# One run-time branch per engine instead of one in every turn: a gated cross-attention and expert block on one core

## The chip, the core and the metric

The kernel runs on one core of a Trainium2 chip. A core has a matrix engine (TensorE, PE), three engines for elementwise work (VectorE or DVE, ScalarE or ACT, GpSimd or POOL) and SyncE (SP), which here only starts DMA transfers. Each engine follows its own stream of instructions, and the streams wait for one another on semaphores. The metric is the time of one execution in microseconds (us), lower is better.

## The reference, cut to what matters

```python
def reference(x, ctx, mask, g_xattn, g_ffn, ...):      # x (32, 56, 512), ctx (32, 1500, 512)
    q = layernorm(x) @ w_q.T                            # 32 heads of 16, 8 key/value groups
    k, v = ctx @ w_k.T, ctx @ w_v.T
    scores = where(mask, q k / 4, finfo.min)            # mask (56, 1500), the same for all 32 batches
    x = x + tanh(g_xattn) * (softmax(scores) @ v) @ w_out.T
    h = layernorm(x)
    gates = softmax([h, modality_ratio] @ gate_w + gate_b)
    top_val, top_idx = top_k(gates, 2); top_val /= sum(top_val)
    for i in range(2):                                  # the experts of a batch: those of its first token
        x = x + tanh(g_ffn) * top_val[..., i] * expert(top_idx[:, 0, i], h)
    return x                                            # expert: 512 -> 512 -> 512 with tanh, gelu or silu
```

The mask marks only keys at the end of the 1500 as seen. When all seen keys lie in one window of 32, one window of context per batch is all that the softmax needs. A mask of another kind needs all 47 windows.

## The kernel before, in words

**Turns.** The 32 batches are worked in 8 groups of four batches (224 rows, two halves of 112). A "turn" is one stretch of the software pipeline: it does the attention of group D ("this"), the expert block of group D-1 ("prev") and the first steps of group D+1 ("next"). The turns are `lead`, `first` (group 0), `mid` for groups 1 to 6, `last` (group 7) and `tail`. The first `mid` turn (`second=True`) also rounds the expert weights. `over_turns` (L120) walks them: lead, first and the second turn are written out, groups 2 to 6 run in a hardware loop (`eng.Fori(2, DUOS - 1)`), last and tail are written out again. PE, ACT, DVE and POOL use it; SP has a loop of its own. Within a turn the order of the work on each engine is fixed by hand, and semaphores with counts tie the engines together (in the loop, counts are registers).

**The flag.** The mask is looked at once, at the start: DVE computes `verdict_i[0, 1]`, which is 1 where one window does not do. PE, ACT, DVE and SP each read it into a register in the lead. In every turn with a "this", each of these four engines then has an `If(flag > 0)` around the general path, a loop over the 47 windows. On SP and ACT it is `general` (L402), on DVE and PE it is written in place (L1293, L1715). With the inputs here the flag is 0, so every such `If` jumps over its body. On PE the jump stands between the attention outputs (`do_output`, L1491) and the transposes of the next group's rows (`turn_x`, L1440, `bank<-ident,xn`). On DVE it stands before `attention_norm` (L1120, `on_all`). On ACT it stands between `normalise` (L744, `xn`) and the second half of the gelu (`up(3, ...)`, L709). On SP it stands before the 16 small transfers that spread the values (`VB<-v_sb`).

**Names in the steps below.** `S0` to `S3` are the score products (L1470), `PT0` to `PT3` the transposes of the probabilities (L1477; each waits for POOL's L624, which divides by the sums), `O0`, `O1` the attention outputs (L1491), `W0`, `W1` the output projection (`w_slots,OT`), `up0` to `up5` and `dn0` to `dn5` the expert products (`hT,w_slots` and `w_slots,act`), all three by the helper at L1461 to L1463. `W0` waits until ACT (L768) and DVE (L1140) have written `OT`.

Of the kernel before, what the change touches and what calls it, by code (L numbers as in the profile page):

```python
# [17 lines left out]
ALU = mybir.AluOpType  # L18
# [10 lines left out]
WIN = 32  # L29
# [33 lines left out]
def flamingo_block(nc, x, ctx_rows, mask, g_attn, g_ffn, wq, wk, wv, wo, gate_w, gate_r, gate_b, w1, b1, w2, b2, out):  # L63
# [4 lines left out]
    DUOS = TOK // (2 * U)  # L68
# [9 lines left out]
    LAST = KEYS - WIN  # L78
# [17 lines left out]
    class Turn:  # L96


        def __init__(self, kind, D, second=False):
            self.kind, self.D, self.second = kind, D, second  # L100
            self.this, self.next, self.prev = (present(k, kind) for k in ("this", "next", "prev"))
# [17 lines left out]

    def over_turns(eng, body):  # L120

        body(Turn("lead", -1))
        body(Turn("first", 0))
        body(Turn("mid", 1, second=True))
        with eng.Fori(2, DUOS - 1) as D:
            body(Turn("mid", D))
        body(Turn("last", DUOS - 1))
        body(Turn("tail", DUOS))

    WINDOWS = KEYS // WIN  # L130
# [7 lines left out]
    with ExitStack() as stack:  # L138
# [66 lines left out]
        verdict = sb("verdict", [1, 16])  # L205
        verdict_i = sb("verdict_i", [1, 2], I32)
# [101 lines left out]
        verdict_ready = sem("verdict_ready")  # L308
# [92 lines left out]

        def general(eng, flag, D, body, after=None):  # L402

            with eng.If(flag > 0):
                with eng.Fori(0, WINDOWS) as c:
                    body(D * (WINDOWS + 1) + c, c * WIN, False)
                body(D * (WINDOWS + 1) + WINDOWS, LAST, True)
                if after is not None:
                    after()

# [6 lines left out]
        def _(sp):  # L417
# [22 lines left out]
            def body(turn, ahead=True):  # L440
                D = turn.D
# [34 lines left out]
                if turn.this:  # L476
                    def window(n, first_key, last):
                        sp.wait_ge(g_pe, n * G_PE + 1)
                        carried(sp)
                        for b in range(NB):  # L480
                            sp.dma_start(g_ctx[WIN * b:WIN * (b + 1), :],
                                         ctx_v[D, b, bass.ds(first_key, WIN), :]).then_inc(g_loaded, 16)

                    general(sp, flag, D, window)
                    if turn.next:
                        spread_context_values()
# [14 lines left out]
            sp.wait_ge(verdict_ready, 1)  # L501
            flag = sp.value_load(verdict_i[0:1, 1:2], min_val=0, max_val=1)
            body(Turn("lead", -1))
            body(Turn("first", 0))
            with sp.Fori(1, DUOS - 2) as D:
                body(Turn("mid", D))
            body(Turn("mid", DUOS - 2), ahead=False)
            body(Turn("last", DUOS - 1), ahead=False)
            body(Turn("tail", DUOS), ahead=False)
            sp.wait_ge(y_stored, 16 * (DUOS + 1) + 1)  # L510
# [3 lines left out]
        def _(pool):  # L514
# [142 lines left out]

            over_turns(pool, body)


        @block.scalar
        def _(sca):
            a = nc.scalar
            sca.dma_start(gw_sb[:], gate_w).then_inc(gate_loaded, 16)
            squared = [0]
# [28 lines left out]

            def body(turn):
                D = turn.D
# [75 lines left out]

                if turn.kind == "lead":
# [4 lines left out]
                    sca.wait_ge(verdict_ready, 1)  # L778
                    flags.append(sca.value_load(verdict_i[0:1, 1:2], min_val=0, max_val=1))
# [12 lines left out]
                    normalise(1)  # L792
                    round_weights(WO + 2, W1, 2)
# [97 lines left out]

            flags = []
            over_turns(sca, body)


        @block.vector
        def _(dve):
            v = nc.vector
# [16 lines left out]
            norm_steps = [0]  # L915
# [38 lines left out]
            for u in range(2):  # L954
# [18 lines left out]
                                        ALU.add, ALU.max))  # L973
            v.tensor_scalar(verdict_i[:, 1:2], verdict[:, 6:7], 0.0, None, ALU.is_gt).then_inc(verdict_ready, 1)
            dve.wait_ge(alive_turned, 1)
# [33 lines left out]
            start = dve.value_load(verdict_i[0:1, 0:1], min_val=0, max_val=LAST)  # L1009
            flag = dve.value_load(verdict_i[0:1, 1:2], min_val=0, max_val=1)  # L1010

# [25 lines left out]
            def body(turn):  # L1037
# [208 lines left out]
                if turn.this:  # L1246
# [45 lines left out]

                    with dve.If(flag > 0):  # L1293
                        v.memset(g_top[:], -3e38)
# [118 lines left out]

            GATE_STEPS = 20
            over_turns(dve, body)


        @block.tensor
        def _(pe):
# [84 lines left out]

            def body(turn):
                D = turn.D
# [108 lines left out]

                if turn.kind == "lead":
                    find_window()
# [7 lines left out]
                    do_grams("gram_o", WO, 1)  # L1625
                    pe.wait_ge(verdict_ready, 1)
                    flags.append(pe.value_load(verdict_i[0:1, 1:2], min_val=0, max_val=1))
                    turn_context()
# [67 lines left out]
                if turn.this:  # L1696
# [77 lines left out]

            flags = []
            over_turns(pe, body)


# [42 lines left out]
```

## Time and profile before

| | us |
|---|---|
| median of 3 runs (lowest, highest) | 467.68 (467.14, 468.98) |
| the profiled execution | 471.9 |
| its span, first to last instruction | 470.1 |
| TensorE busy in the span | 434.6 (92%) |
| VectorE, ScalarE, GpSimd busy | 326.6, 250.5, 187.9 |
| mean granted TensorE clock | 0.985 of full speed |

All times in rows are microseconds from the start of the span. "Idle before <-releaser" tells how long an engine stood still ahead of an instruction and what ended that; the word "issue" stands there when the trace shows no other engine for which it waited. A turn of the loop takes 52.2 us.

### The profile page before, as it was taken

What the parts mean: (1) busy time and instruction counts of PE and PEld (TensorE: products, weight loads), DVE (VectorE), ACT (ScalarE), POOL (GpSimd) and SP (SyncE); (2) the same over time, 40 slices, a digit from 0 to 9 for tenths busy, and PEclk for the clock granted to TensorE, in tenths of its full rate; (3) what the DMA queues carried; (4) which work ended last, traced back from release to release, by engine and by line L of the source; (5) the groups of instructions that cost most, each with busy time, mean ns of one, the idle gap of its engine ahead of it and who ended that gap; (6) DMA issues with size and microseconds to landing.
All of it is one profiled execution on the core that took longest, in us unless ns stands there. A gap on an engine that the chain in (4) does not pass through costs nothing.

```text
span 470.1 us, 9940 instructions
## 1 busy us (share of the span) xinstructions
PE 434.6 (92%) x3437; PEld 354.9 (75%) x3437; DVE 326.6 (69%) x821; ACT 250.5 (53%) x477; POOL 187.9 (40%) x276
## 2 busy tenths in 40 slices
PE   2776799899998999999999999999999999899997
PEld 1775499796797769896799669885899669765974
DVE  6665859599894756676595947586695759485584
ACT  4573655993468415870468424970488326633440
POOL 7313122204760336505750535405840547055260
PEclk9999799899999999999999999999999999899999
DMA  8698010100032002210031003100020002000101
GB/s 282 232 352 210 7 40 24 45 7 1 0 103 48 4 0 62 65 22 0 1 100 45 2 0 96 48 5 0 1 78 7 1 0 80 3 1 1 41 1 39
DMA packets 19684, 24.18 MB, mean 51 GB/s; under 512 B 12120, under 2 KB 12344, under 8 KB 19112
## 3 DMA queue, kind: packets, MB, share of 16 engines
q1 hardware_dynamic: 19192, 17.22, 13.5%
q10 hardware_dynamic: 432, 6.30, 3.5%
q8 instruction: 21, 0.34, 0.4%
q14 instruction: 39, 0.32, 0.2%
HBM read 19.31 MB, written 3.67 MB: 49 GB/s over the span
## 4 chain that ended last, share of the span: by engine, by line
PE 67%; issue 11%; POOL 10%; DVE 6%; ACT 3%; DMA 1%; POOLq 0%; DVEq 0%; ACTq 0%
PE bank L1461 18%; PE bank L1462 18%; PE bank L1463 18%; PE bank L1470 2%; POOL probs L624 2%; POOL b_sum L617 2%; PE bank L1440 2%; PE bank L1491 2%; PE bank L1477 2%; POOL b_part L611 2%; PE bank L1449 2%; POOL y L601 1%; DVE ln_st L910 1%; POOL ln_r L646 1%; ACT w_slots L680 1%
## 5 line engine op out<-in xcount | busy, mean ns | idle before, releaser
L1461 PE MATMUL bank<-hT,w_slots 128*128 128x224 f16 x384 | 100.6, 262 | 2.1 <-issue 2.1
L1462 PE MATMUL bank<-hT,w_slots 128*128 128x224 f16 x384 | 100.6, 262 | 0.1
L1463 PE MATMUL bank<-hT,w_slots 128*128 128x224 f16 x384 | 100.6, 262 | 0.0
L1461 PE MATMUL bank<-w_slots,act 128*112 128x512 f16 x192 | 72.9, 380 | 0.0
L1463 PE MATMUL bank<-w_slots,act 128*112 128x512 f16 x192 | 72.8, 379 | 0.0
L1462 PE MATMUL bank<-w_slots,act 128*112 128x512 f16 x192 | 72.8, 379 | 0.0
L883 ACT ACTIVATE h<-x,ln_r 112x512 f32<-112x512 f32 x16 | 13.0, 814 | 98.5 <-POOL ln_r L648 98.5
L611 POOL TENSOR_TENSOR b_sum<-b_sb,coef 112x512 f32<-112x512 f32 x15 | 15.6, 1039 | 111.3 <-DVE coef L1088 111.3
L624 POOL TENSOR_TENSOR probs<-probs,sum_rec 112x512 f32<-112x512 f32 x32 | 32.6, 1048 | 46.0 <-DVE sum_rec L1054 46.0
L1461 PEld LDWEIGHTS bank<-hT,w_slots 128*128 128x128 f16 x384 | 39.3, 102 | 2.8 <-issue 2.5
L617 POOL TENSOR_TENSOR b_sum<-b_sum,b_part 112x512 f32<-112x512 f32 x30 | 40.1, 1338 | 2.4
L1462 PEld LDWEIGHTS bank<-hT,w_slots 128*128 128x128 f16 x384 | 38.0, 99 | 0.6 <-issue 0.3
L1463 PEld LDWEIGHTS bank<-hT,w_slots 128*128 128x128 f16 x384 | 38.0, 99 | 0.3
L1463 PEld LDWEIGHTS bank<-w_slots,act 128*112 128x112 f16 x192 | 25.0, 130 | 16.5
L709 ACT ACTIVATE act_t<-bank,b_sb,un_up 128x224 f32<-128x224 f32 x64 | 30.8, 531 | 11.6 <-PE bank L1463 11.4
L1069 DVE SCALAR_TENSOR_TENSOR y<-bank,coef_down,y 112x512 f32<-112x512 f32 x32 | 23.8, 747 | 18.9 <-PE bank L1463 18.7
L1461 PEld LDWEIGHTS bank<-w_slots,act 128*112 128x112 f16 x192 | 25.0, 130 | 15.1
L1462 PEld LDWEIGHTS bank<-w_slots,act 128*112 128x112 f16 x192 | 25.0, 130 | 15.1
L700 ACT ACTIVATE probs<-probs 112x512 f32<-112x512 f32 x32 | 20.1, 630 | 27.8 <-DVE probs L1045 27.6
L611 POOL TENSOR_TENSOR b_part<-b_sb,coef 112x512 f32<-112x512 f32 x30 | 33.7, 1122 | 2.4
L1462 PE MATMUL bank<-xnT,w_slots 128*128 128x224 f16 x128 | 33.1, 259 | 0.0
L1463 PE MATMUL bank<-xnT,w_slots 128*128 128x224 f16 x128 | 33.1, 259 | 0.0
(225 smaller groups left out, 1024.8 us busy)
## 6 DMA issues: line engine op xcount, KB each, us to landing
w_slots<-w ACTq DMA_DIRECT2D x2, 3072.0 KB, 11.3
x_sb<-x SPq DMA_DIRECT2D x8, 448.0 KB, 3.7
xr<-x SPq DMA_DIRECT2D x8, 448.0 KB, 5.1
out<-y SPq DMA_DIRECT2D x7, 448.0 KB, 3.2
ctx_sb<-ctx_rows SPq DMA_DIRECT2D x32, 64.0 KB, 3.5
VB<-v_sb SPq DMA_DIRECT2D x128, 4.0 KB, 1.8
w_slots<-wq SPq DMA_DIRECT2D x1, 1024.0 KB, 6.0
w_slots<-wo SPq DMA_DIRECT2D x1, 1024.0 KB, 8.5
```

The costliest lines, as they stand in the source:

```text
L611: g.tensor_tensor((b2_part if e else b2_sum)[:, u, :], b2_sb[:, e, :], coef[:, u, e:e + 1].broadcast_to([U, DM]), ALU.mult).then_inc(b2_st ...
L617: g.tensor_tensor(b2_sum[:, u, :], b2_sum[:, u, :], b2_part[:, u, :], ALU.add).then_inc(b2_step, 1)
L624: g.tensor_tensor(probs[:, b], probs[:, b], sum_rec[:, b, :].unsqueeze(2).broadcast_to([U, HP * J * S, WIN]), ALU.mult).then_inc(probs_sca ...
L700: a.activation(probs[:, b], probs[:, b], ACT.Exp).then_inc(probs_ready, 1)
L709: ins = a.activation(act_t[:, i % 4, m, :], bank[BANK[f"up{i}"]][:, m * 2 * U:(m + 1) * 2 * U], func, bias=bias[:, k:k + 1], scale=unscale)
L883: a.activation(h[:, u, :], x1[:, u, :], ACT.Identity, bias=ln2_r[:, u, 2:3], scale=ln2_r[:, u, 1:2]).then_inc(h_ready, 1)
L1069: v.scalar_tensor_tensor(y[:, u, :], bank[BANK[f"dn{i}"]][0:U, :], coef_down[:, u, e:e + 1], rows[:, u, :], ALU.mult, ALU.add).then_inc(y_ ...
L1440: last = t.transpose(dst[:, k * rows:(k + 1) * rows], src[:, k * P:(k + 1) * P], ident[0:rows, 0:rows])
L1449: last = t.matmul(dst, half, half, start=i == 0, stop=i == n * DM // P - 1)
L1461: t.matmul(dst, left(0), right(0), start=i == 0, stop=False)
L1462: t.matmul(dst, left(0), right(1), start=False, stop=False)
L1463: last = t.matmul(dst, left(1), right(0), start=False, stop=i == len(pairs) - 1)
```

## The change

The mask's flag is turned round (`is_le` instead of `is_gt`: it is now 1 where one window does), and each of PE, ACT, DVE and SP branches on it once, right where it reads it in the lead. The arm that is taken with these inputs stands first. It holds all the rest of the engine's work with every turn written out (`all_turns`): no loop, no `If`, and all semaphore counts are constants. The general path with its loops (`all_turns_general`, turns made with `general=True`) is the `Else` arm. What stood ahead of the flag's reading in the lead is now `body(Turn("lead", -1), opening=True)`. POOL has no branch; its turns are written out too. The order of the computing within a turn does not change.

```diff
-    def over_turns(eng, body):
+    def all_turns(body):
         body(Turn("lead", -1))
         body(Turn("first", 0))
-        body(Turn("mid", 1, second=True))
-        with eng.Fori(2, DUOS - 1) as D:
-            body(Turn("mid", D))
+        for D in range(1, DUOS - 1):
+            body(Turn("mid", D, second=D == 1))
         body(Turn("last", DUOS - 1))
         body(Turn("tail", DUOS))
+    def all_turns_general(eng, body):
...
-        def general(eng, flag, D, body, after=None):
-            with eng.If(flag > 0):
-                with eng.Fori(0, WINDOWS) as c:
-                    body(D * (WINDOWS + 1) + c, c * WIN, False)
-                body(D * (WINDOWS + 1) + WINDOWS, LAST, True)
...
# SP, ACT, DVE and PE, in each turn
-                    general(sca, flags[0], D, window, after)
+                    if turn.general:
+                        all_windows(sca, D, window)
+                        after()
...
-                    with pe.If(flags[0] > 0):
+                    if turn.general:
...
# once per engine, PE's as the example
-            flags = []
-            over_turns(pe, body)
+            body(Turn("lead", -1), opening=True)
+            pe.wait_ge(verdict_ready, 1)
+            one_window = pe.value_load(verdict_i[0:1, 1:2], min_val=0, max_val=1)
+            with pe.If(one_window > 0):
+                all_turns(body)
+            with pe.Else():
+                all_turns_general(pe, body)
```

PE's stream in the turn `first`, before, from the outputs of the attention to the jump over the general path (`g_ctx` and the like are the general path's tiles):

```order
L1491 MATMUL bank<-PT,VB 64x224 x8
L1715 COMPARE_AND_BRANCH
L1719 UNCONDITIONAL_BRANCH
L1719 ISA
L1702 ISA
L1440 MATMUL bank<-ident,g_ctx 128x128 x4
```

The same place in the changed kernel (its helpers stand 29 lines further down):

```order
L1506 MATMUL bank<-ident,probs 128x112 x16
L1615 MATMUL bank<-sq,ones 128x6
L1520 MATMUL bank<-PT,VB 64x224 x8
L1469 MATMUL bank<-ident,xn 128x112 x8
L1620 MATMUL bank<-v_sq,ones 128x1
L1490 MATMUL bank<-w_slots,OT 112x512
```

The outputs are followed at once by the transposes of `xn`; the 48 rows of branches, register steps and general matmuls that lay between them are now in the other arm.

DVE's stream before, at the bottom of the loop over groups 2 to 6 (the compare and branch goes back to the loop's first instruction; what stands behind it is the turn `last`):

```order
L913 BN_AGGR ln_mv<-ln_st 112x2
L373 REGISTER_ALU
L1069 SCALAR_TENSOR_TENSOR y<-bank,coef_down,y 112x512 x2
L373 REGISTER_ALU
L1069 SCALAR_TENSOR_TENSOR y<-bank,coef_down,y 112x512
L125 REGISTER_ALU
L125 COMPARE_AND_BRANCH
L1043 TENSOR_REDUCE top<-bank 112x16
```

The same place in the changed kernel, between two written-out turns:

```order
L937 BN_AGGR ln_mv<-ln_st 112x2
L1093 SCALAR_TENSOR_TENSOR y<-bank,coef_down,y 112x512 x3
L1067 TENSOR_REDUCE top<-bank 112x16
L1069 TENSOR_TENSOR probs<-bank,top 112x512
L1195 SCALAR_TENSOR_TENSOR hT<-bank,hT 128x4x112 x2
```

The register steps and the branch are gone: the first score maximum of a turn (`top`) follows straight on the last `y` of the turn before.

ACT's stream before, from the end of the general path to the gelu's second half:

```order
L844 ACTIVATE probs,g_sq<-probs 112x4x256
L404 UNCONDITIONAL_BRANCH
L709 ACT_TABLE_LOAD
L709 ACTIVATE act_t<-bank,b_sb,un_up 128x224 x2
L716 ACTIVATE act<-act_t,scale 128x448 x2
```

And in the changed kernel's common arm, from the gelu's first half on:

```order
L724 ACT_TABLE_LOAD
L724 ACTIVATE act_t<-bank,b_sb,un_up 128x224 x2
L752 ACTIVATE PT<-bank 128x448 x2
L759 ACTIVATE xn<-x_sb,ln_r 112x512 x2
L724 ACTIVATE act_t<-bank,b_sb,un_up 128x224 x2
L731 ACTIVATE act<-act_t,scale 128x448 x2
```

One load of the activation table serves both halves of the gelu, where a second load stood behind the general path before.

## Rows read from the trace of the kernel before

**Rows 1.** Page part 1: busy us (share of span) xinstructions, by engine

```profile
PE 434.6 (92%) x3437; PEld 354.9 (75%) x3437; DVE 326.6 (69%) x821; ACT 250.5 (53%) x477; POOL 187.9 (40%) x276
```

**Rows 2.** Waits of PE: engine, output, line <- releaser: total us, times, longest

```profile
PE bank L1440 <- issue: 9.2, 3, 4.7
...
PE bank L1477 <- POOL probs L624: 4.3, 11, 0.8
...
PE bank L1461 <- issue: 2.1, 1, 2.1
```

**Rows 3.** Timeline, turn first: start us, us, engine, line, operation [idle before <-releaser]

```profile
49.50 1.39 PE L1440 MATMUL bank<-ident,xn 112*128 112x112 f32 x8 [4.68 <-issue]
...
51.66 0.65 PE L1461 MATMUL bank<-w_slots,OT 128*112 128x512 f16 x1 [0.52 <-DVE OT L1140]
...
47.58 0.15 DVE L1120 TENSOR_SCALAR on_all<-v_norm 128x1 f32<-128x1 f32 x1 [4.40 <-issue]
...
49.51 1.46 ACT L768 ACTIVATE OT<-bank,on_scale 128x224 f16<-128x224 f32 x4 [5.90 <-DVE un_on L1132]
```

**Rows 4.** Timeline of the second turn: ACT, PE and DVE around the branch and W0

```profile
88.20 1.51 ACT L744 ACTIVATE xn<-x_sb,ln_r 112x512 f32<-112x512 f32 x2
89.73 1.28 ACT L709 ACT_TABLE_LOAD   x1
...
90.87 1.72 PE L1440 MATMUL bank<-ident,xn 112*128 112x112 f32 x8 [2.27 <-issue]
...
92.70 0.35 PE L1461 MATMUL bank<-hT,w_slots 128*128 128x224 f16 x1
...
111.52 1.53 DVE L1140 SCALAR_TENSOR_TENSOR OT<-bank,on_scale,OT 128x224 f16<-128x224 f32 x4
...
113.15 0.38 PE L1461 MATMUL bank<-w_slots,OT 128*112 128x512 f16 x1
```

**Rows 5.** Timeline, PE behind the branch: the loop's first pass, its second

```profile
145.98 0.98 PE L1440 MATMUL bank<-ident,xn 112*128 112x112 f32 x8 [2.22 <-issue]
...
198.22 0.99 PE L1440 MATMUL bank<-ident,xn 112*128 112x112 f32 x8
```

**Rows 6.** Timeline, group 4: DVE behind the loop's back edge, PE's PT0 and PT1

```profile
232.68 0.69 DVE L1043 TENSOR_REDUCE top<-bank 112x16 f32<-112x512 f32 x1 [2.46 <-issue]
...
241.88 0.60 PE L1477 MATMUL bank<-ident,probs 112*128 112x112 f32 x4 [0.17 <-POOL probs L624]
242.89 0.32 PE L1477 MATMUL bank<-ident,probs 112*128 112x112 f32 x1 [0.40 <-POOL probs L624]
```

**Rows 7.** Timeline, DVE's first score maximum behind the loop's last pass

```profile
387.06 0.69 DVE L1043 TENSOR_REDUCE top<-bank 112x16 f32<-112x512 f32 x1
```

**Rows 8.** Stretches: us, busy (x) PE PEld DVE ACT POOL, granted clock, DMA, GB/s

```profile
49.50:56.50 7.00, 6.47 (x22) 4.11 (x23) 6.90 (x18) 5.79 (x12) 0.49 (x1) 0.53 0.07 8
...
90.90:94.20 3.30, 3.30 (x19) 3.01 (x20) 0.70 (x3) 3.29 (x8) 0.55 (x1) 0.50 0.60 153
92.70:123.70 31.00, 31.00 (x197) 22.53 (x198) 27.62 (x67) 19.02 (x35) 9.58 (x15) 0.98 0.03 5
146.00:150.00 4.00, 3.92 (x40) 3.67 (x41) 2.37 (x12) 3.69 (x8) 0.00 (x0) 1.00 0.22 60
408.30:411.50 3.20, 3.20 (x20) 2.61 (x18) 2.85 (x16) 0.79 (x2) 0.00 (x0) 0.50 0.00 0
```

**Rows 9.** Groups by line, ACT: line, operation, count, busy us, mean ns, idle before

```profile
L709 ACT ACT_TABLE_LOAD x15 | 19.2, 1283 | 0.3
```

**Rows 10.** Timeline: the last VectorE instruction and the last transfer

```profile
466.65 0.75 DVE L1069 SCALAR_TENSOR_TENSOR y<-bank,coef_down,y 112x512 f32<-112x512 f32 x1 [1.84 <-PE bank L1463]
467.43 0.32 SPq L491 DMA_DIRECT2D out<-y  x1
```

**Rows 11.** Page part 3: instruction queues: packets, MB, share of 16 DMA engines

```profile
q8 instruction: 21, 0.34, 0.4%
q14 instruction: 39, 0.32, 0.2%
```

More of the change, by code:

```diff
@@ L96, in flamingo_block, with __init__ @@
     class Turn:
-        def __init__(self, kind, D, second=False):
-            self.kind, self.D, self.second = kind, D, second
+        def __init__(self, kind, D, second=False, general=False):
+            self.kind, self.D, self.second, self.general = kind, D, second, general
             self.this, self.next, self.prev = (present(k, kind) for k in ("this", "next", "prev"))
@@ L118, in before @@
             return at + in_turn("last", bank)
-    def over_turns(eng, body):
+    def all_turns(body):
         body(Turn("lead", -1))
         body(Turn("first", 0))
-        body(Turn("mid", 1, second=True))
-        with eng.Fori(2, DUOS - 1) as D:
-            body(Turn("mid", D))
+        for D in range(1, DUOS - 1):
+            body(Turn("mid", D, second=D == 1))
         body(Turn("last", DUOS - 1))
         body(Turn("tail", DUOS))
+    def all_turns_general(eng, body):
+        body(Turn("lead", -1, general=True))
+        body(Turn("first", 0, general=True))
+        body(Turn("mid", 1, second=True, general=True))
+        with eng.Fori(2, DUOS - 1) as D:
+            body(Turn("mid", D, general=True))
+        body(Turn("last", DUOS - 1, general=True))
+        body(Turn("tail", DUOS, general=True))
     WINDOWS = KEYS // WIN
@@ L400, in carried, with all_windows @@
             eng.sem_inc(waits_carried, 1)
-        def general(eng, flag, D, body, after=None):
-            with eng.If(flag > 0):
-                with eng.Fori(0, WINDOWS) as c:
-                    body(D * (WINDOWS + 1) + c, c * WIN, False)
-                body(D * (WINDOWS + 1) + WINDOWS, LAST, True)
-                if after is not None:
-                    after()
+        def all_windows(eng, D, body):
+            with eng.Fori(0, WINDOWS) as c:
+                body(D * (WINDOWS + 1) + c, c * WIN, False)
+            body(D * (WINDOWS + 1) + WINDOWS, LAST, True)
         G_BANK = [bank[b] for b in (1, 3, 6, 7)]
@@ L501, in _ @@
             sp.wait_ge(verdict_ready, 1)
[L502 to L509, printed above, removed]
+            one_window = sp.value_load(verdict_i[0:1, 1:2], min_val=0, max_val=1)
+            with sp.If(one_window > 0):
+                body(Turn("lead", -1))
+                body(Turn("first", 0))
+                for D in range(1, DUOS - 1):
+                    body(Turn("mid", D), ahead=D < DUOS - 2)
+                body(Turn("last", DUOS - 1), ahead=False)
+                body(Turn("tail", DUOS), ahead=False)
+            with sp.Else():
+                body(Turn("lead", -1, general=True))
+                body(Turn("first", 0, general=True))
+                with sp.Fori(1, DUOS - 2) as D:
+                    body(Turn("mid", D, general=True))
+                body(Turn("mid", DUOS - 2, general=True), ahead=False)
+                body(Turn("last", DUOS - 1, general=True), ahead=False)
+                body(Turn("tail", DUOS, general=True), ahead=False)
             sp.wait_ge(y_stored, 16 * (DUOS + 1) + 1)
@@ L693, in _, with body @@
             square_sum(N_Q + 1, gw_sb[:])
-            def body(turn):
+            def body(turn, opening=False):
                 D = turn.D
@@ L771, in round_output @@
                         last.then_inc(OT_hi, 1)
-                if turn.kind == "lead":
+                if opening:
                     normalise(0)
@@ L777, in body @@
                     round_weights(WQ + 2, WO, 1)
-                    sca.wait_ge(verdict_ready, 1)
-                    flags.append(sca.value_load(verdict_i[0:1, 1:2], min_val=0, max_val=1))
+                    return
+                if turn.kind == "lead":
                     turned_context()
@@ L1291, in window @@
                         assert k[0] == G_DVE
-                    with dve.If(flag > 0):
+                    if turn.general:
                         v.memset(g_top[:], -3e38)
@@ L1414, in _ @@
             GATE_STEPS = 20
-            over_turns(dve, body)
+            steps_by_now = norm_steps[0]
+            with dve.If(one_window > 0):
+                all_turns(body)
+            with dve.Else():
+                norm_steps[0] = steps_by_now
+                all_turns_general(dve, body)
         @block.tensor
@@ L1503, in value_item, with body @@
                 return chain(dst, [(turned[:, k, :], wv_sb[:, k, :]) for k in range(KC)])
-            def body(turn):
+            def body(turn, opening=False):
                 D = turn.D
@@ L1614, in do_keys_values @@
                     done("KV", value_item(dst[:, P:2 * P], ctxT_sb))
-                if turn.kind == "lead":
+                if opening:
                     find_window()
@@ L1625, in body @@
                     do_grams("gram_o", WO, 1)
-                    pe.wait_ge(verdict_ready, 1)
-                    flags.append(pe.value_load(verdict_i[0:1, 1:2], min_val=0, max_val=1))
+                    return
+                if turn.kind == "lead":
                     turn_context()
@@ L1713, in window @@
                             output_item(G_BANK[1], g_VB, b).then_inc(g_pe, 1)
-                    with pe.If(flags[0] > 0):
+                    if turn.general:
                         for name in ("xT0", "xT1", "gram_down", "up5"):
@@ L1773, in body @@
                     do_norms("norms_down", N_W2, NORMS, 2 + 2 * NE)
[L1775 to L1776 removed]
+            body(Turn("lead", -1), opening=True)
+            pe.wait_ge(verdict_ready, 1)
+            one_window = pe.value_load(verdict_i[0:1, 1:2], min_val=0, max_val=1)
+            with pe.If(one_window > 0):
+                all_turns(body)
+            with pe.Else():
+                all_turns_general(pe, body)
 def kernel(**inputs):
```

16 lines of the change are left out of this document (11 added, 5 removed).

## The prediction

> **What bounds the kernel now.** I read the page's busy shares first, then PE's waits, then the timeline at each wait, then the granted clock in the stretches behind. PE is busy for 434.6 us of a span of 470.1 [rows 1]: the kernel is bound by the matrix engine, so only idle time of PE, or time at PE's lower clock, can be won. Its list of waits shows what kind of idle time that is: 9.2 us in three waits ahead of the `xn` transposes and 2.1 us ahead of an expert product, all put down to "issue", that is, to no other engine, and 4.3 us in 11 waits for POOL's division of the probabilities [rows 2]. The code places the "issue" waits: each stands right behind the `If` that jumps over the general path, in the turns first, second, the loop's first pass, and last: 4.68, 2.27, 2.22 and 2.13 us [rows 2, 3, 4, 5]. The loop's later passes take the same jump with no wait at all [rows 5], so it is not the compare or the branch that costs; it is the first arrival at code that PE has not yet run. DVE pays at its own branches too: 4.40 us in the first turn [rows 3], and 2.46 us behind the loop's back edge [rows 6], while it falls out of the loop's last pass with no wait [rows 7]. Not taking a branch is thus cheap.
>
> The Trainium skill ("Runtime: NRT & Kernel Launch", Instruction fetch mechanics) says the same of taken branches: a target outside the two fetched pages stalls the engine until a DMA has brought the page. The trace agrees (2.1 to 4.7 us per first arrival).
>
> A second price stands behind three of the four waits: PE comes back at 1.2 instead of 2.4 GHz. The granted clock is 0.53 over 49.5 to 56.5, 0.50 over 90.9 to 94.2 and 0.50 over 408.3 to 411.5, but 1.00 over 146 to 150, although PE had been idle for 2.2 us there as well [rows 8].
>
> **The change part by part.** *Added at the start:* one compare and branch, not taken, on each of PE, ACT, DVE and SP in the lead; the flag's reading was there before. The loop's exit bounds it, also a compare and branch not taken: it shows no idle time [rows 7]. I take 0.2 us, since DVE's branch lies on the lead's chain; bounds 0 and 0.5.
>
> The Trainium skill ("Advanced Engine Details and Errata", Control Flow Timing) has about 108 ns for a compare and branch; by it this term is 0.1 us. No row here shows it alone.
>
> *Turn first.* The jump's wait on DVE delays `on_all`, from which ACT's `OT` copy (5.90 us idle), DVE's `OT` and W0 at 51.66 follow [rows 3]. Without it that chain is 4.40 us earlier: W0 at 47.3. PE itself is done with the outputs at 44.8 and needs some 1.1 us for `xn` and `vnorm`, so it still waits 1.2 us for `OT`; its own 4.68 us are not the measure. A gap of 1.2 us is shorter than the 2.2 us that left the clock alone at 146, so I take the clock to stay up: W0 and W1 ran from 51.66 to 56.5 at 0.53 [rows 8], which gives back 4.84 x 0.47 = 2.3 us. Sum 6.7 us; bounds 4.4 (the clock falls all the same) and 7.2. Next late there: DVE, 6.90 of 7.0 us busy [rows 8]; it moves up by the same 4.40 us and stays just ahead.
>
> *Second turn.* `xn` ends at 89.71, so the transposes can't be done before about 90.2, and the expert product that starts at 92.70 starts at 90.35: 2.35 us; 1.5 us of half clock behind it (92.70 to 94.2) give 0.75 more. PE would reach W0 3.1 us earlier than 113.15. But DVE, busy 27.6 of 31 us in this stretch [rows 8], has the first half of `OT` written at 112.3 (111.52 and half of 1.53). It moves up only by what ACT saves, the second table load of 1.28 us ahead of the gelu and `xnT` [rows 4], and had 0.9 us of slack. I take 2.2 us; bounds 1.3 and 3.1.
>
> *Loop, first pass (group 2).* 2.22 us [rows 5]; full clock on both sides, rows ready. The bounds are 1.5 (`xn` a little late) and 2.3.
>
> *Loop, groups 3 to 6.* PE has nothing to win at the branch. DVE's back edge puts the scores 2.46 us late; POOL's divided probabilities are then late for PT0 and PT1 by 0.17 and 0.40 us [rows 6]; four such turns make 2.1 us (the first of them has only the 0.40). Written out, DVE starts when S0 is ready, some 2.1 us earlier, more than the waits. Bounds 0 and 2.5. DVE's waits at its `If`s in the loop count nothing: PE has expert products there that need nothing of DVE.
>
> *Turn last.* 2.13 us, and 3.2 us at half clock [rows 8] give 1.6: 3.7. DVE's and ACT's chains there wait for PE. The two short waits for PT0 and PT1 stay: no back edge lies ahead of them [rows 7]. Bounds 2.1 and 3.8.
>
> *Counted at nothing.* Seven of 22 gelu and exp table loads (8 of the 15 on L709 are left, 1.28 us each [rows 9]): ACT is not the bound outside the second turn. SP's and POOL's jumps: nothing on PE's list waits for the value spread, and POOL's long waits are for DVE. Register steps for the counts: hidden in queues. At the end each of the four engines jumps from the common arm over the general one, for the first time: DVE after 467.4 and SP after 467.75 [rows 10], at 2.1 to 2.5 us each [rows 2, 6], which arrives at 469.5 to 470.2; the last transfer covers that, since the span ends at 470.1. At the first turn's 4.4 it would add 2 us. Bounds 0 and 2.
>
> *Fetching more code.* The loop's body was fetched once and run five times; written out it is fetched five times. The instruction queues moved 21 packets of 16 KB and 39 of 8 KB, 0.4% and 0.2% of the DMA engines' time [rows 11]. The turns first, second, last and tail are straight code run once already, and in the second PE was busy for 31.0 of 31.0 us from 92.7 to 123.7 [rows 8]: straight code streams in without a stall. Cost 0; the other end is rival B.
>
> *Sum.* 6.7 + 2.2 + 2.2 + 2.1 + 3.7 - 0.2 = 16.7 us, from 471.9 of the profiled execution (span 470.1 and 1.8 around it): 455.2. The median of the runs, 467.68, lies 4.2 us under the profiled execution; the sum consists of waits that every execution has, so I take it off the median unchanged: 451.0.
>
> **The rivals.**
> A: *the gaps move instead of going.* The clock falls in the first turn all the same, it does not come back sooner elsewhere, DVE in the second turn gives only 1.3, POOL is late again: 4.4 + 1.3 + 2.2 + 2.1 - 0.2 = 9.8, so 457.9. For it: DVE is full in the first two turns [rows 8], and the clock's fall behind gaps of equal size is not regular. Against it: in the quiet turns all other engines wait for PE.
>
> B: *slower, by fetching.* PE's code of the loop comes five times from memory and PE stands still at each packet as it does at a first arrival. 21 packets over six stretches of code (lead, first, second, one pass, last, tail) are 3.5 a turn; four more passes are 14 packets; at 2.2 us [rows 5] 31 us, less 16.7: 482. It decides from 16.7 / 14 = 1.2 us a packet. Against it: the second turn's 31 us without a gap [rows 8].
>
> The Trainium skill's page on the runtime, in the same section, holds a page crossing for mostly hidden, the next page being fetched while the present one runs; by it B costs nothing. The second turn's rows agree.
>
> C: *more than the sum.* All upper bounds hold, 7.2 + 3.1 + 2.3 + 2.5 + 3.8 = 18.9, and the other waits for POOL go too, since DVE and ACT shed register steps and table loads: 4.3 less 2.1 is 2.2 [rows 2]. With 21.1 us less it is 446.6.
>
> D: *it does not do what it says*: the branch is laid out so that the common arm is jumped to, or the first arrivals stall where they did. Then one wait of 4.4 us remains in the lead, where DVE's chain is bare: 455.4; within A's span.
>
> **How the numbers follow.** My forecast 0.67 (own range 447 to 455), A with D 0.20, C 0.08, B 0.05. The range of 8 in 10 runs from 445.5, just past C, to 458.5, just past A. What a measurement of this kernel can tell from no change is 0.5%, 2.3 us: 465.3 to 470.0. My forecast, A, C and D all lie below it: faster 0.94, same 0.02, slower 0.04.
>
> **What would show it.** Right: PE's list of waits has no "issue" row of 2 us and more behind the attention outputs; W0 of the first turn starts near 47 and ends near 52.5; the clock stands at 1.00 in the first, second and last turn; PT0 and PT1 of groups 3 to 6 have no wait for POOL; a loop turn takes 51.6 instead of 52.2 us; q8 has about 30 packets (21 and the 14 of the four passes, less what was fetched of the general path). Wrong in part: a half clock behind a short gap in the first turn (A), PE idle ahead of W0 in the second turn by more than 1 us. Wrong: idle PE put down to "issue" in the middle of expert products of groups 3 to 6 (B), or a span that ends more than 3 us behind the last `y`.

## The result and the profile after

| | before | after |
|---|---|---|
| median (lowest to highest; runs) | 468.33 (467.14 to 469.60; 4) | 455.35 (453.96 to 455.62; 4) |
| profiled execution | 471.9 | 455.32 |
| its span | 470.1 | 453.6 |

The changed kernel takes 0.9674 of the time (95% interval 0.9623 to 0.9726): 13.0 us less. The forecast was 451.0, so it was 4.35 us too low, inside its range. Of that, 0.65 us is before's median, 467.68 in three runs and 468.33 with a fourth; the rest is a gain of 13.0 us in place of 16.7. From the profiled execution it forecast 455.2; that came out at 455.32.

Page part 1, the line that answers [rows 1]:

```profile
PE 428.3 (94%) x3437; PEld 352.5 (78%) x3437; DVE 326.0 (72%) x821; ACT 241.1 (53%) x470; POOL 188.3 (42%) x276
```

PE's list of waits (total us, times, longest), against [rows 2]:

```profile
PE bank L1463 <- DVE ends L986: 9.2, 1, 9.2
PE bank L1526 <- ACT ctxT_sb L764: 2.9, 2, 2.1
PE bank L1490 <- DVE OT L1164: 2.4, 2, 1.7
PE bank L1506 <- POOL probs L639: 2.1, 5, 0.6
PE bank L1499 <- ACT QT L769: 2.1, 1, 2.1
```

No row says "issue" any more: 11.3 us of it are gone. Half of POOL's 4.3 us went too, and a wait of 0.5 us ahead of W0 for `OT` has grown to 2.4 us.

Timeline, PE: the lead's scores (L1499), the first turn's `O0`, `xn` and W0, the second turn's `xn`, `up4` and W0, `xn` of group 2 (the loop's first pass before), PT0 and PT1 of group 4, and the first expert product behind the last turn's outputs:

```profile
30.16 5.38 PE L1499 MATMUL bank<-KB,QT 128*112 128x128 f32 x32 [2.06 <-ACT QT L769]
...
44.51 1.73 PE L1520 MATMUL bank<-PT,VB 128*64 128x224 f32 x16
46.17 0.99 PE L1469 MATMUL bank<-ident,xn 112*128 112x112 f32 x8
...
48.98 0.39 PE L1490 MATMUL bank<-w_slots,OT 128*112 128x512 f16 x1 [1.69 <-DVE OT L1164]
...
83.99 0.29 PE L1469 MATMUL bank<-ident,xn 112*128 112x112 f32 x1 [0.55 <-ACT xn L759]
...
85.26 0.26 PE L1490 MATMUL bank<-hT,w_slots 128*128 128x224 f16 x1
...
105.89 0.39 PE L1490 MATMUL bank<-w_slots,OT 128*112 128x512 f16 x1 [0.75 <-DVE OT L1164]
...
136.44 0.98 PE L1469 MATMUL bank<-ident,xn 112*128 112x112 f32 x8
...
231.00 0.93 PE L1506 MATMUL bank<-ident,probs 112*128 112x112 f32 x8
...
391.32 0.27 PE L1490 MATMUL bank<-hT,w_slots 128*128 128x224 f16 x1
```

The gaps of [rows 3, 4, 5] and of the last turn are closed but for 0.55 us, and PT0 and PT1 are eight products in a row where [rows 6] show two waits. The granted clock in the stretches of [rows 8] (busy PE, PEld, DVE, ACT, POOL; clock; DMA):

```profile
30.10:33.80 3.70, 3.65 (x19) 3.68 (x20) 1.66 (x3) 3.64 (x12) 0.00 (x0) 0.56 0.90 385
48.90:57.00 8.10, 8.02 (x73) 5.96 (x74) 7.79 (x19) 5.26 (x9) 0.95 (x4) 1.00 0.07 7
83.90:89.90 6.00, 5.78 (x59) 5.63 (x60) 2.98 (x11) 5.98 (x12) 0.55 (x1) 1.00 0.30 83
...
389.50:396.00 6.50, 6.50 (x68) 5.74 (x66) 2.24 (x17) 4.53 (x8) 0.00 (x0) 1.00 0.01 3
```

Full clock where [rows 8] had half, but half clock in a new place, the lead's scores. In the first profile of before they took 3.72 us, behind a longer wait for the same `QT`:

```profile
30.14 3.72 PE L1470 MATMUL bank<-KB,QT 128*112 128x128 f32 x32 [2.40 <-ACT QT L754]
```

The rows that answer [rows 9, 10, 11], from ACT's lines, the timeline and the page:

```profile
L724 ACT ACT_TABLE_LOAD x8 | 10.3, 1283 | 0.1
```

```profile
449.22 0.75 DVE L1093 SCALAR_TENSOR_TENSOR y<-bank,coef_down,y 112x512 f32<-112x512 f32 x1 [1.84 <-PE bank L1492]
```

```profile
q8 instruction: 29, 0.48, 0.5%
q14 instruction: 21, 0.17, 0.1%
```

The whole balance of the two profiled executions, from the starts of the same product in each (us):

| stretch | before | after | won | forecast |
|---|---|---|---|---|
| lead: start to O0 | 43.09 | 44.51 | -1.42 | -0.2 |
| first: O0 to second turn's `ctxT` (67.24; 62.07) | 24.15 | 17.56 | 6.59 | 6.7 |
| second: to its W0 | 45.91 | 43.82 | 2.09 | 2.2 |
| group 2: to its W0 (166.92; 157.13) | 53.77 | 51.24 | 2.53 | 2.22 |
| groups 3 to 6: to W0 of group 6 (375.63; 362.04) | 208.71 | 204.91 | 3.80 | 2.1 |
| last: to its W0 (421.29; 403.85) | 45.66 | 41.81 | 3.85 | 3.7 |
| to the start of the last `y` | 45.36 | 45.37 | 0 | 0 |
| from there to the end of the span | 3.45 | 4.38 | -0.93 | 0 |
| sum | | | 16.5 | 16.7 |

Three entries need a cause: the lead, groups 3 to 6, and the end. And the medians differ by 3.6 us less than the profiled executions.

### The profile page after: what moved, and what is told of

It is laid out like the page before. It is cut to its first block, busy times and chain, and to the rows that moved or that the text cites. A ratio compares the mean times of both kernels' runs of the same rounds, so it can differ in the third digit from the quotient of the medians.

```text
span 453.6 us, 9254 instructions
## 1 busy us (share of the span) xinstructions
PE 428.3 (94%) x3437; PEld 352.5 (78%) x3437; DVE 326.0 (72%) x821; ACT 241.1 (53%) x470; POOL 188.3 (42%) x276
## 4 chain that ended last, share of the span: by engine, by line
PE 82%; DVE 9%; ACT 4%; issue 2%; POOL 1%; DMA 1%; DVEq 0%; ACTq 0%
PE bank L1490 21%; PE bank L1492 21%; PE bank L1491 21%; PE bank L1499 6%; PE bank L1469 3%; PE bank L1520 2%; PE bank L1506 2%; DVE w_slots L958 2%; PE bank L1478 2%; PE bank L1526 1%; PE bank L1484 1%; ACT w_slots L695 1%; DMA x_sb<-x 1%; PE bank L1704 1%; ACT PT L752 1%
## 5 line engine op out<-in xcount | busy, mean ns | idle before, releaser
L1490 PE MATMUL bank<-hT,w_slots 128*128 128x224 f16 x384 | 99.5, 259 | 0.0
L1492 PE MATMUL bank<-hT,w_slots 128*128 128x224 f16 x384 | 99.5, 259 | 0.0
L1491 PE MATMUL bank<-hT,w_slots 128*128 128x224 f16 x384 | 99.5, 259 | 0.0
L1490 PEld LDWEIGHTS bank<-hT,w_slots 128*128 128x128 f16 x384 | 38.6, 101 | 0.3 <-issue 0.3
L1492 PEld LDWEIGHTS bank<-w_slots,act 128*112 128x112 f16 x192 | 25.0, 130 | 16.5
L1491 PEld LDWEIGHTS bank<-hT,w_slots 128*128 128x128 f16 x384 | 37.5, 98 | 0.0
L1492 PEld LDWEIGHTS bank<-hT,w_slots 128*128 128x128 f16 x384 | 37.5, 98 | 0.0
L1499 PE MATMUL bank<-KB,QT 128*112 128x128 f32 x256 | 32.0, 282 | 2.1 <-ACT QT L769 2.1
```

What stands on the lines that cost most here:

```text
L1490: t.matmul(dst, left(0), right(0), start=i == 0, stop=False)
L1491: t.matmul(dst, left(0), right(1), start=False, stop=False)
L1492: last = t.matmul(dst, left(1), right(0), start=False, stop=i == len(pairs) - 1)
L1499: last = t.matmul(dst[0:U, c:c + P], QT[:, b, j, 2 * hp:2 * hp + 2, :].rearrange("p c q -> p (c q)"), keys[:, b, S * j:S * (j + 1), :], st ...
```

## The experiments

**Before, once more.** No edit.

> The kernel before, run once more, for a second profile and the granted clock of every execution. The profiled execution of before took 471.9 us at a mean clock of 0.985, its other runs 467.1 to 469.6. Theory 1: the 3.6 us between them are half clock behind the gaps that the branches leave (2.3 in the first turn, 0.75 in the second, 1.6 in the last: 4.7 us in all), and executions differ in which of these gaps pulls the clock down; then runs near 468 show a mean clock near 0.993, and a profile of one shows full clock behind at least one of the three gaps. Theory 2: they lie outside the engines' work (launch, first loads); then the clock is 0.985 in all runs and W0 of the last turn starts as late behind the first turn's W0 as in the first profile.

Measured: 469.3 median of 10 runs (467.11 to 473.66), 0.9995 of before (0.9953 to 1.0036). The clock is not the same in all: 0.988 at 467.11, 0.974 at 473.66; 13 runs of before beside it went from 467.03 at 0.988 to 473.56 at 0.974. A mean clock lower by 0.014 over 470 us is 6.6 us, as much as the whole spread; but the clock is not all of it, since runs at one clock, 0.988, still lie between 467.03 and 469.87. The second profile (472.19, clock 0.981) shows where (same columns as above):

```profile
30.10:36.00 5.90, 4.69 (x28) 4.72 (x29) 3.77 (x7) 5.58 (x16) 0.00 (x0) 0.71 1.02 372
50.00:57.00 7.00, 4.53 (x17) 3.21 (x18) 6.32 (x26) 3.57 (x8) 1.89 (x2) 0.50 0.08 9
93.60:97.00 3.40, 3.40 (x20) 3.08 (x21) 0.63 (x2) 3.39 (x8) 0.55 (x1) 0.54 0.57 148
408.80:412.00 3.20, 3.17 (x34) 3.20 (x35) 2.25 (x17) 1.22 (x4) 0.00 (x0) 1.00 0.02 5
```

Half clock in the lead, where the first profile had none, and full clock in the last turn, where it had half. So theory 1 holds: a gap of about two microseconds may pull the clock down or not, and executions differ in which one does. In the lead it is half here, behind a wait of 1.89 us, and was full in the first profile, behind 2.40; in the last turn it is full here, behind 1.75, and was half there, behind 2.13. Its number was off: runs near 468 stood at 0.988 to 0.992, not 0.993.

**Groups 3 to 6: the loop or the Ifs?** Three kernels. The first writes the groups out and keeps every If:

```diff
 # before
-        body(Turn("mid", 1, second=True))
-        with eng.Fori(2, DUOS - 1) as D:
-            body(Turn("mid", D))
+        for D in range(1, DUOS - 1):
+            body(Turn("mid", D, second=D == 1))
```

> Before, with groups 2 to 6 written out on PE, ACT, DVE and POOL, and the If of every turn kept. Theory 1 (a first arrival costs 2.1 to 2.5 us, a repeated one nothing): the back edges' 3.7 us go, but each of groups 3 to 6 now jumps over a general path of its own that PE has not seen: 4 x 2.2 = 8.8 us more; about 5 us slower than before, 473, with four more waits of 2.2 us ahead of the xn transposes put down to issue. Theory 2 (loops and registers cost, jumps don't): 3 to 4 us faster than before, 464.

Measured: 478.82 (477.65 to 482.23), 1.0224 of before (1.0153 to 1.0295). PE, `xn` of groups 3 to 6, then the clock in the 5.7 to 7.2 us behind each:

```profile
198.63 1.19 PE L1439 MATMUL bank<-ident,xn 112*128 112x112 f32 x8 [2.23 <-issue]
...
253.68 1.59 PE L1439 MATMUL bank<-ident,xn 112*128 112x112 f32 x8 [2.13 <-issue]
...
308.92 0.96 PE L1439 MATMUL bank<-ident,xn 112*128 112x112 f32 x8 [2.33 <-issue]
...
362.28 1.00 PE L1439 MATMUL bank<-ident,xn 112*128 112x112 f32 x8 [1.97 <-issue]
```

```profile
198.60:205.80 7.20, 7.17 (x58) 6.68 (x59) 5.15 (x28) 4.25 (x8) 0.00 (x0) 0.76 0.16 37
253.70:260.90 7.20, 7.20 (x59) 6.84 (x60) 4.92 (x28) 4.41 (x8) 0.00 (x0) 0.76 0.15 37
308.90:314.60 5.70, 5.68 (x59) 5.51 (x60) 3.90 (x24) 4.13 (x8) 0.00 (x0) 1.00 0.17 39
362.30:369.50 7.20, 7.20 (x59) 6.61 (x60) 4.95 (x28) 4.44 (x9) 0.00 (x0) 0.76 0.08 11
```

The same If that cost nothing on the loop's second pass [rows 5] costs 2.2 us on its first arrival, four times, and behind three of the four gaps the clock was half for a while, 1.7 us each (7.2 us at 0.76). 8.7 + 5.2 - 3.8 = 10.1 us more; from the scores of group 3 to those of the last turn the trace has 10.1. Theory 1 holds, and its 5 us lacked the clock.

The second kernel is the changed one with the loop left in the common arm:

```diff
 # after, all_turns
-        for D in range(1, DUOS - 1):
-            body(Turn("mid", D, second=D == 1))
+        body(Turn("mid", 1, second=True))
+        with eng.Fori(2, DUOS - 1) as D:
+            body(Turn("mid", D))
```

> The changed kernel, but its common arm keeps the loop over groups 2 to 6 (SP's loop too). Theory 1: all that the Ifs cost is gone, the back edges stay: 455.4 + 3.7 = 459, a loop turn of PE 52.2 us, and PT0 and PT1 wait for POOL by 0.2 and 0.4 us again. Theory 2 (the written-out code is most of the gain, by constants in place of register steps): 463 to 465.

Measured: 455.53 (455.34 to 455.56), 0.9711 of before (0.9659 to 0.9763): as fast as the changed kernel (0.9674, 0.9623 to 0.9726). Both theories were wrong. The profiles agree too: the starts of PE's products agree with those of the changed kernel within 0.02 us from the first turn on; a turn takes 51.2 us, loop or not. The third kernel asks what became of the back edge:

```diff
 # branch once, loop kept; DVE only
-                    if turn.general:
+                    if turn.general or (turn.kind == "mid" and not turn.second):
+                        jump = nullcontext() if turn.general else dve.If(one_window < 1)
+                        jump.__enter__()
...
+                        jump.__exit__(None, None, None)
```

> The kernel with one branch and the loop kept (455.5 us, no late probabilities), and in the loop alone DVE's If over the general path put back: DVE's body has 331 instructions again instead of 142, the other engines' stay short. Theory 1: DVE's jump back over a long body is what costs: the first score maximum waits about 2.4 us again, PT0 and PT1 are late, a turn takes 52.2 us instead of 51.2, in all about 3.7 us more, 459. Theory 2: the probabilities were late by the other engines' Ifs: 455.5 and turns of 51.2 us.

Measured: 459.34 (457.11 to 459.97), 0.9789 of before (0.974 to 0.9837). The recorded 331 and 142 are rows of a listing like those shown ahead of the prediction, without semaphore steps and with a run of like instructions as one row; the loop of the program itself has 420 DVE instructions with the If and 161 without. DVE's first score maximum of group 4 with the short body, then, with the long one, this and PE's PT1:

```profile
220.23 0.69 DVE L1069 TENSOR_REDUCE top<-bank 112x16 f32<-112x512 f32 x1 [0.56 <-PE bank L1501]
```

```profile
223.76 0.69 DVE L1069 TENSOR_REDUCE top<-bank 112x16 f32<-112x512 f32 x1 [2.31 <-issue]
...
233.97 0.60 PE L1511 MATMUL bank<-ident,probs 112*128 112x112 f32 x4 [0.40 <-POOL probs L641]
```

From O0 of group 2 to O0 of the last turn PE needs 258.1 us with the long body and 254.9 with the short one: 3.2 us more, of 3.7 expected. Theory 1 holds: the jump back stalls DVE when the loop's body holds the skipped general path. With that path in another arm it is free, and writing the loop out wins nothing more. Whether the length of the body does it, or the If in it as such, was not run apart. The Trainium skill ("Runtime: NRT & Kernel Launch", Instruction fetch mechanics) gives most engines room for 512 instructions in two pages of 256, PE four times as many. The traces don't contradict it: DVE's 420 instructions back, more than a page, stall, its 161, less than one, do not, and the longer body of PE leaves no wait behind its back edge among [rows 2].

DVE also stands still at its If, and in every pass of the loop, not only in the first: 1.67 to 1.84 us before, 1.72 to 2.11 here. In the second pass, at the place where PE has no wait [rows 5], before has

```profile
197.86 0.15 DVE L1120 TENSOR_SCALAR on_all<-v_norm 128x1 f32<-128x1 f32 x1 [1.67 <-issue]
```

These stalls are hidden: DVE ends the last `y` of a pass 0.5 us behind PE's first score product, with the If or without it.

**The first turn: DVE's jump or PE's?** In the changed kernel one engine gets its If back, in this turn alone:

```diff
# DVE's; PE's is the same with pe.If
-                    if turn.general:
+                    if turn.general or turn.kind == "first":
+                        jump = nullcontext() if turn.general else dve.If(one_window < 1)
+                        jump.__enter__()
...
+                        jump.__exit__(None, None, None)
```

> The changed kernel with DVE's If over the general path put back in the first turn alone. Theory 1 (DVE's jump is the first turn's wait): on_all comes 4.1 to 4.4 us later, W0 starts at 53 instead of 49 (47.4 where the lead is at full clock), W0 and W1 run at half clock behind the gap for another 2.3: 459.5 to 462. Theory 2 (PE's jump was the wait): 455.4, W0 where it was.

> The changed kernel with PE's If over the general path put back in the first turn alone. Theory 1 (DVE's jump is the measure, PE's own is nearly as long): the xn transposes start 2.5 to 4.7 us later, W0 at 50.5 to 52.4 instead of 49, with 0 to 2.3 us of half clock: 457 to 461; less than with DVE's, and the two do not add up to the 4.12 us that the first turn won. Theory 2 (PE's jump lies beside its wait for OT, 1.7 us of it here): under 1 us, 456.

Measured: DVE's If 460.14 (459.50 to 460.83; 0.9822 of before, 0.9781 to 0.9864), PE's If 458.56 (456.34 to 459.80; 0.9778, 0.973 to 0.9826). PE's rows of the changed kernel's second profile, then PE's and DVE's with DVE's If, then PE's with PE's If:

```profile
44.87 0.99 PE L1469 MATMUL bank<-ident,xn 112*128 112x112 f32 x8
...
47.41 0.39 PE L1490 MATMUL bank<-w_slots,OT 128*112 128x512 f16 x1 [1.42 <-DVE OT L1164]
```

```profile
44.73 0.98 PE L1472 MATMUL bank<-ident,xn 112*128 112x112 f32 x8
...
46.98 0.15 DVE L1144 TENSOR_SCALAR on_all<-v_norm 128x1 f32<-128x1 f32 x1 [3.82 <-issue]
...
51.06 0.65 PE L1493 MATMUL bank<-w_slots,OT 128*112 128x512 f16 x1 [5.21 <-DVE OT L1164]
```

```profile
50.03 0.96 PE L1469 MATMUL bank<-ident,xn 112*128 112x112 f32 x8 [3.53 <-issue]
...
50.98 0.61 PE L1490 MATMUL bank<-w_slots,OT 128*112 128x512 f16 x1
```

With DVE's If W0 comes 3.8 us later behind `xn` than in the changed kernel's second profile (6.33 against 2.54), and W0 to the gram products behind it take 7.82 instead of 5.19 at the low clock: 6.4 us, nearly the whole 6.59 of this turn. The medians lie only 4.7 us apart (460.14 and 455.40), but the two profiled executions, both with the lead's scores at full clock, 6.3 (460.15 and 453.82). With PE's If W0 comes 1.7 us later behind O0 (6.21 against 4.47 in the changed kernel's first profile; in both the lead's scores are at half clock), and the half clock behind it costs another 1.7. So DVE's chain was the measure, as predicted, and the two don't add.

**The ends: which arm stands first?** The changed kernel without the other arm, with SP's arms swapped, and with all four engines' arms swapped:

```diff
# SP's arms, cut to their heads
-            with sp.If(one_window > 0):   # common arm
...
-            with sp.Else():               # general arm
...
+            with sp.If(one_window < 1):   # general arm
...
+            with sp.Else():               # common arm
...
```

> The changed kernel with the common arm alone: no branch on the flag, no Else arm (it leaves out the general path, which these inputs don't use). Theory 1: the branch not taken in the lead costs 0.1 to 0.2 us, and the first-time jump over the Else arm at the end 0.9 us; about 1 us faster than the changed kernel, 454.3, and the span ends 2.7 us behind the end of the last y instead of 3.6. Theory 2: the last transfer covers the jump, as predicted: 455.2 and 3.6 us.

> The changed kernel, with SP's two arms swapped: the general arm stands first, SP jumps in the lead and falls out of the common arm at the end. Theory 1: of the four jumps at the end SP's is the last, since it starts behind the issue of the last transfer; without it the span ends 2.7 us behind the last y instead of 3.6, and SP's jump in the lead is hidden, since its next transfers wait for the values: 454.4. Theory 2: DVE's jump, which starts at the end of the last y, arrives as late: 455.3.

> The changed kernel with the general arm first on all four engines, so that the common arm is jumped to in the lead and fallen out of at the end. Theory 1 (rival D of the prediction): the first arrivals now stall in the lead, where ACT's turned context and DVE's bias are on the way to the first scores: 1.5 to 4.4 us more in the lead, 0.75 to 0.9 less at the end, 456 to 459, and the first scores start at 31.7 to 34.6 instead of 30.2. Theory 2: the engines' waits in the lead cover the jumps as they did SP's: 454.5, scores at 30.2. Which arm stands first is then of no account but for SP.

Measured: no Else arm 454.36 (454.33 to 454.69; 0.9687 of before, 0.9635 to 0.9739), SP swapped 454.61 (452.72 to 454.76; 0.9689, 0.9652 to 0.9726), all swapped 458.57 (456.25 to 460.29; 0.9781, 0.9731 to 0.9832). From SP's list of waits with SP swapped:

```profile
SPq L147 <- DMA out<-y: 2.1, 1, 2.1
```

The changed kernel's list lacks this row: SP came back from its jump after the last transfer had landed. With SP swapped it waits for the landing again, and the span ends 2.9 us behind the end of the last `y` instead of 3.6 (2.7 before, and 2.75 without the Else arm). So SP's jump was most of the end's 0.9 us, and the other engines' were covered. With all four swapped, PE's first product in the common arm, DVE's first step there and PE's scores read

```profile
19.39 1.11 PE L1469 MATMUL bank<-ident,ctx_sb 128*128 128x128 f32 x4 [2.70 <-issue]
...
26.75 0.23 DVE L1207 TENSOR_SCALAR gw_split<-gw_sb,scale 128x12 f16<-128x12 f32 x1 [5.04 <-issue]
...
36.09 3.72 PE L1499 MATMUL bank<-KB,QT 128*112 128x128 f32 x32 [1.70 <-ACT QT L769]
```

and O0 starts at 49.03 instead of 44.51. The scores start 5.9 us later than in the changed kernel, beyond the 1.5 to 4.4 expected; the time grew by 3.2 us only, since here they ran at full clock and the end is 0.9 us shorter. DVE stood still for 5.04 us, PE for 2.70, and PE then waited another 2.56 for DVE's `sq`; ACT shows no such wait. So in the lead DVE's jump is dear, PE's lies partly beside it, and SP's is free there.

**The lead's half clock.** The changed kernel again, and with nine extra products:

```diff
+                    if turn.kind == "first":
+                        warm = item("S0")
+                        for _ in range(9):
+                            t.matmul(warm[:], w_split[:, WQ, 0, 0:P], w_split[:, WQ, 0, :], start=True, stop=True)
```

> The changed kernel once more, as the measure for the next ones: 455.3 us again. In its first profile the scores of the lead ran at half clock (32 products in 5.38 us instead of 3.72, behind PE's wait of 2.06 us for ACT's QT) and one of four runs had 453.96 at a clock of 0.996 instead of 0.992. If that fall is the rule, most runs lie at 455.3 and a few 1.5 us below; if it is an accident of the first runs, they spread as those of before do (467.0 to 473.6).

> The changed kernel, with nine extra products of 128x512 (their result is overwritten by the first scores) in PE's wait for QT in the lead. Theory 1: the clock falls there because PE stood still; with PE busy the scores take 3.7 us again, all behind them starts 1.7 us earlier, 453.7. Theory 2: the fall has another cause, or the time comes back as a longer wait behind the scores (POOL's probabilities): 455.3.

Measured: again 455.40 (0.9714 of before, 0.9678 to 0.975): two runs at 453.6 and 453.8 with clocks of 0.996 and 1.000, four from 455.4 to 455.5 at 0.992. With the extra products 453.89 (453.43 to 456.74; 0.9699, 0.966 to 0.9739), five of six runs below 454.6. PE there:

```profile
27.86 2.10 PE L1677 MATMUL bank<-w_slots 128*128 128x512 f16 x9
30.07 3.72 PE L1499 MATMUL bank<-KB,QT 128*112 128x128 f32 x32
...
43.29 3.20 PE L1520 MATMUL bank<-PT,VB 128*64 128x224 f32 x16
46.42 1.14 PE L1469 MATMUL bank<-ident,xn 112*128 112x112 f32 x8
...
47.56 0.40 PE L1490 MATMUL bank<-w_slots,OT 128*112 128x512 f16 x1
```

The gap is full and the scores are at full clock, as theory 1 has it. But the fall did not go; it moved. `O0` now takes 3.20 us instead of 1.73, at a clock of 0.60 over 43.2 to 47.5. That costs nothing: W0 starts at 47.56 without a wait, where in the second profile it starts at 47.41 after waiting 1.42 us for `OT`. The profile of the next kernel shows the same (`O0` 2.65 us, `xn` 1.69). So the extra products put the half clock where PE has time to spare.

In the second profile of the unaltered kernel (453.82) the scores took 3.72 us as well:

```profile
30.26 3.72 PE L1499 MATMUL bank<-KB,QT 128*112 128x128 f32 x32 [2.35 <-ACT QT L769]
```

The wait of 2.35 is longer than the 2.06 ahead of the scores at half clock. Over the twelve profiles without extra products, before's among them, the scores are at half clock in seven, behind waits of 1.89 to 2.75 us, and at full clock in five, behind 1.70 to 2.52. What decides it is not the gap's length alone; these runs don't settle it. One run with the extra products, at 456.74, was not profiled and stays unexplained.

**Both together.** The extra products and SP's swapped arms.

> The changed kernel with both edits that helped: nine extra products in PE's wait for QT, and SP's general arm first. Theory 1: they act in different places (lead and end) and add up: 455.4 - 1.5 - 0.75 = 453.1, at a clock of 0.996 or above. Theory 2: they don't add up, since one of them shifts the other's wait: 453.9.

Measured: 453.27 (453.03 to 453.82), 0.9678 of before (0.9648 to 0.9708); 2.1 us under the changed kernel's 455.40, against 2.25 expected. Its median is the lowest of the three (453.89 and 454.61 for either edit alone), and it keeps the general path. That it beats both is not shown beyond that: their runs overlap (single runs with SP swapped went down to 452.72), they were not run side by side, and the ratios to before are too wide, since before itself spreads by 5 us and more.

## Why the prediction was right, and where not

- *What bounds the kernel, and the waits as first arrivals:* right for PE, shown by the four new waits of 1.97 to 2.33 us when the groups were written out with their Ifs. On DVE a repeated arrival is not free: it stands still at its If in all five passes of the loop (1.67 to 1.84 us).
- *First turn, 6.7:* 6.59, by the chain named (3.8 to 4.1 us of DVE's `on_all` to `OT`) and the clock behind it (2.5). W0 came at 48.98, not 47.3, because the lead was late by 1.42; in the second profile it came at 47.41. The wait ahead of W0, put at 1.2 us, is 1.4 by the prediction's own figures (47.3 less 44.8 and 1.1), and was 1.69 and 1.42.
- *Second turn, 2.2; group 2, 2.2; last, 3.7:* 2.09, 2.53 and 3.85. In the second, PE reached W0 early and waits 0.75 us for `OT`, as said. The last turn's gain is 2.2 of gap and 1.6 of clock.
- *Groups 3 to 6, 2.1:* 3.80. Two faults. The size was read from the idle time in [rows 6], 0.57 us a turn. The intervals say more: in group 4, from up0's start to PT0's, 4.93 us before and 4.60 after; from PT0's start to that of up2, 1.45 and 0.77: 1.01 a turn. A wait in the midst of pipelined transposes also stretches what counts as busy: two times four took 0.60 us each, where eight in a row take 0.93. And writing out was not what won it: in the loop kept DVE starts when S0 is ready as well. The prediction took the price for one of the back edge itself. "DVE's waits at its `If`s in the loop count nothing" holds for the waits; what it left out is that the general path inside the loop's body makes the jump back dear.
- *Lead, 0.2:* the branch cost no more than that (the scores start at 30.16 against 30.14), but 1.7 us of half clock came in a gap that the change did not touch. The second profiles, of before at half and of the changed kernel at full clock there, show that it goes with the execution and not with the change. The prediction treated [rows 8] as the only places where the clock falls.
- *End, 0:* 0.93. "The last transfer covers that" held for DVE and failed for SP. Its jump was put at 2.1 to 2.5 us behind the issue of that transfer, sizes read from PE and DVE; the span ends 3.3 us behind it (450.33 to 453.6), where it ended 2.4 behind it before.
- *Fetching, 0:* right. 29 packets came on q8, as against "about 30", and no product of groups 3 to 6 waits for "issue". Rival B is out, D was tested with the arms swapped (458.57 where it said 455.4), and of A the moved clock came in the first profile, in the lead, where before's second profile has it too. C's extra gain did not come: 2.1 us of waits for POOL stayed. A loop turn takes 51.2 us, where 51.6 was the sign.
- *From 455.2 to 451.0:* this is the step that made the forecast too low. "The sum consists of waits that every execution has, so I take it off the median unchanged" is false for 4.7 of the 16.7 us (2.3, 0.75 and 1.6), which are clock. The profiled execution of before was 4.2 us over the median. In the 23 later runs such a distance goes with the mean clock, so I put most of it down to more falls than usual; that is argued from those runs, not shown for this execution. What was won from falls there could not be won again from a median with fewer of them. That the 455.2 fitted to 0.1 us was luck: 2.1 us more than forecast in groups 2 to 7, 2.15 less in lead and end.

## What to carry to other kernels

Code that is skipped at run time still costs: here a first arrival behind it stalled an engine for 1.6 to 5.0 us, and inside the loop it made DVE's jump back cost 2.2 to 2.5 us a pass. So branch once where the flag is read, with the common arm first on engines that are needed there, and last on one that has slack there but ends the kernel; a loop without the skipped path may stay. When the clock makes part of a gain, compare several executions of before first, and don't take a profiled execution's falls off a median. And when an edit takes a fall of the clock away in one place, look for it in the next: it may only have moved.

## What was not expected of the hardware

- The clock after a gap of about 2 us is a matter of the single execution: at half after 2.06 us and at full after 2.35 in the same place of the same kernel. Runs of before went from 465.54 to 473.66, with two more at 474.63 and 480.5; those of the changed kernel spread by 2.0 in all.
- A jump costs differently by place: in the first turn 4.40, 4.28, 3.82 and 1.55 us on DVE and 4.68, 2.55, 3.17 and 3.53 on PE, over the profiles; 1.75 to 2.33 on PE in later turns. Why was not tried.
- The Trainium skill ("Runtime: NRT & Kernel Launch", Instruction fetch mechanics) has a taken branch stall where the target lies outside two fetched pages. PE's jumps pass over 152 to 165 instructions of the program (a row of the listings ahead of the prediction can stand for several), 129 of them products, which count twice in the trace, as a load and a product; DVE's pass over 226 to 258. Counted so, each is under 300, against 512 in two pages; by that figure such jumps would mostly be free, which is an estimate. PE stood still at every first arrival in these traces (1.75 to 4.68 us, one of them put down to ACT), DVE at every pass of the loop; the measurement decides. So the agreement that the prediction states covers the stall, and not the condition.
